# Joined sums and turned features in one 128-row buffer: one projection product per tile in four aggregating layers

### What does this kernel compute?

```python
def _sage_conv(x, src, dst, Wl, bl, Wr):             # first block, twice
    agg = jax.ops.segment_sum(x[src], dst, num_segments=N)
    return agg @ Wl.T + bl + x @ Wr.T
...
def _sage_mean(h, src, dst, W_self, W_neigh, b):     # last block, twice, each with a batch norm behind it
    msg_sum = jax.ops.segment_sum(h[src], dst, num_segments=N_NODES)
    deg = jax.ops.segment_sum(jnp.ones_like(dst, jnp.float32), dst, num_segments=N_NODES)
    h_neigh = msg_sum / jnp.maximum(deg, 1.0)[:, None]
    return h @ W_self.T + h_neigh @ W_neigh.T + b
```

### Which lines change?

The high sums (copied out by ScalarE) and the low sums are joined by VectorE into rows 0 to 63 of a new buffer `stack`; the transposed features go to its rows 64 to 127. The weights of the aggregate and of the node itself lie one above the other in `mats`, and one product per tile takes both. In the averaging layers the node's features are first multiplied by the degree, so that one multiplication by the inverse degree serves both terms. Projections alternate between two PSUM banks, and VectorE reads chunk c-1 after it has joined chunk c.

```diff
-                sp.dma_start(mats[D:2 * D, :, :], mats_in).then_inc(s_mats2, 16)
+                sp.dma_start(mats[D:2 * D, 0:len(MATS) - 1, :], mats_in[:, 1:len(MATS), :]).then_inc(s_mats2, 16)
...
+                    def join(c):
+                        dve.wait_ge(s_out, c + 1)
+                        v.scalar_tensor_tensor(by_tile(stack[0:D, c % 2, :]), blocks(c % 2)[D:2 * D, 0:TC, 0:P], 1.0 / LO_SCALE,
+                                               by_tile(high[:, c % 2, :]), ALU.mult, ALU.add).then_inc(s_rows, 1)
+
+                    def read(c):
+                        dve.wait_ge(s_z, c + 1)
+                        tiles = chunks[c]
+                        zc = z[:, tiles, :]
+                        pa = psum[0:P, 4 + c % 2, 0:TC * D].rearrange("p (t d) -> p t d", d=D)
+                        if mean:
+                            link(v.tensor_tensor(zc, pa, over_features(inv_deg[:, tiles], TC), ALU.mult))
+                            v.tensor_tensor(zc, zc, over_tiles(bias, TC), ALU.add).then_inc(s_zc, 1)
+                        else:
+                            v.tensor_tensor(zc, pa, over_tiles(bias, TC), ALU.add).then_inc(s_zc, 1)
...
+                    if mean:
+                        for tiles in chunks:
+                            v.tensor_tensor(z[:, tiles, :], h[:, tiles, :], over_features(deg[:, tiles], TC), ALU.mult)\
+                                .then_inc(s_count, 1)
                     for c in range(NC):
-                        dve.wait_ge(s_z, c + 1)
-                        zc = z[:, c * TC:(c + 1) * TC, :]
-                        pa = psum[0:P, 4, 0:TC * D].rearrange("p (t d) -> p t d", d=D)
-                        ps = psum[0:P, 5, 0:TC * D].rearrange("p (t d) -> p t d", d=D)
-                        if mean:
-                            link(v.tensor_tensor(zc, pa, over_features(deg[:, c * TC:(c + 1) * TC], TC), ALU.mult))
-                            link(v.tensor_tensor(zc, zc, ps, ALU.add))
-                            v.tensor_tensor(zc, zc, over_tiles(bias, TC), ALU.add).then_inc(s_zc, 1)
...
+                        join(c)
+                        if c >= 1:
+                            read(c - 1)
+                    read(NC - 1)
...
                     for c in range(NC):
                         act.wait_ge(s_agg, c + 1)
                         if c >= 2:
+                            act.wait_ge(s_rows, c - 1)
+                        act.activation(by_tile(high[:, c % 2, :]), blocks(c % 2)[0:D, 0:TC, 0:P], ACT.Copy).then_inc(s_out, 1)
+                        act.wait_ge(s_t, c + 1)
+                        if c >= 2:
                             act.wait_ge(s_z, c - 1)
-                        act.activation(agg[:, c % 2, :].rearrange("p (t q) -> p t q", q=P),
-                                       blocks(c % 2)[:, 0:TC, 0:P], ACT.Copy).then_inc(s_aggc, 1)
-                        act.wait_ge(s_t, c + 1)
-                        act.activation(hT[:, c % 2, :].rearrange("p (t q) -> p t q", q=P),
-                                       blocks(3)[0:D, 0:TC, 0:P], ACT.Copy).then_inc(s_tc, 1)
+                        act.activation(by_tile(stack[D:2 * D, c % 2, :]), blocks(3)[0:D, 0:TC, 0:P], ACT.Copy).then_inc(s_self, 1)
...
                     def project(c):
-                        pe.wait_ge(s_aggc, c + 1)
-                        pe.wait_ge(s_tc, c + 1)
-                        if c >= 1:
-                            pe.wait_ge(s_zc, c)
+                        pe.wait_ge(s_rows, c + 1)
+                        pe.wait_ge(s_self, c + 1)
+                        if c >= 2:
+                            pe.wait_ge(s_zc, c - 1)
                         for t in range(TC):
-                            node = slice(t * P, (t + 1) * P)
-                            cols = slice(t * D, (t + 1) * D)
-                            pe.matmul(psum[0:P, 4, cols], agg[:, c % 2, node], w_agg, start=True, stop=mean)
-                            last = pe.matmul(psum[0:P, 5 if mean else 4, cols], hT[:, c % 2, node], w_self,
-                                             start=mean, stop=True)
+                            last = pe.matmul(psum[0:P, 4 + c % 2, t * D:(t + 1) * D], stack[:, c % 2, t * P:(t + 1) * P], w,
+                                             start=True, stop=True)
                         last.then_inc(s_z, 1)
...
-                for name in ("L0_W1l", "L0_W2l", "S_neigh1"):
-                    w = mats[D:2 * D, MATS.index(name), :]
-                    act.activation(w, w, ACT.Copy, scale=1.0 / LO_SCALE).then_inc(s_wscale, 1)
...
-                            link(v.tensor_scalar(bound_col[:, 1:2], bound_col[:, 0:1], 1.0 / LO_SCALE, None, ALU.mult))
                             w = mats[:, MATS.index("S_neigh2"), :]
                             link(v.tensor_scalar(w[0:D], w[0:D], bound_col[0:D, 0:1], None, ALU.mult))
-                            link(v.tensor_scalar(w[D:2 * D], w[D:2 * D], bound_col[D:2 * D, 1:2], None, ALU.mult))
```

More of the change, by code:

```diff
@@ L51 @@
 assert sum(GCHUNK) == NT
-MATS = ["L0_W1l", "L0_W1r", "L0_W2l", "L0_W2r", "G_W1", "G_W2", "G_W3", "S_self1", "S_neigh1", "S_self2", "S_neigh2"]
+MATS = ["L0_W1l", "L0_W1r", "L0_W2l", "L0_W2r", "G_W1", "G_W2", "G_W3", "S_neigh1", "S_self1", "S_neigh2", "S_self2"]
 VECS = ["L0_b1", "L0_b2", "G_as1", "G_as2", "G_as3", "G_ad1", "G_ad2", "G_ad3", "G_b1", "G_b2", "G_b3",
@@ L97, in gnn @@
         deg = sb("deg", [P, NT], FP32)
+        inv_deg = sb("inv_deg", [P, NT], FP32)
         stat = sb("stat", [P, 4, NT], FP32)
@@ L436, in _, with sage_layer @@
                     act.activation(stat[:, 2, :], stat[:, 1, :], ACT.Sqrt).then_inc(s_std, 1)
[L438 to L447, removed]
+        def sage_layer(tag, h, stack, high, parts, scale, z, bias, w, mean, after_chunk=None, column_sums=None, loops=None):
+            s_scaled, s_high, s_split, s_count, s_t, s_self, s_agg, s_out, s_rows, s_z, s_zc, s_c = (sem(f"{tag}_{n}") for n in (
+                "features_scaled", "high_parts_ready", "parts_ready", "features_counted", "transposed", "self_rows_ready",
+                "aggregated", "high_sums_out", "sums_joined", "projected", "projection_read", "sage_chain"))
             s_sums = sem(f"{tag}_column_sums")
             s_less = None if loops is None else sem(f"{tag}_loops_removed")
+            own_rows = z if mean else h
             blocks = lambda half: psum[:, 2 * half:2 * half + 2, :].rearrange("p a b -> p (a b)")\
                 .rearrange("p (t q) -> p t q", q=128)
+            by_tile = lambda ap: ap.rearrange("p (t q) -> p t q", q=P)
+            chunks = [slice(c * TC, (c + 1) * TC) for c in range(NC)]
             with nc.Block() as block:
@@ L464, in _ @@
                     link = Chain(dve, s_c)
-                    for c in range(NC):
-                        tiles = slice(c * TC, (c + 1) * TC)
+                    def join(c):
[12 more added lines that the diff above has]
+                            v.tensor_tensor(zc, pa, over_tiles(bias, TC), ALU.add).then_inc(s_zc, 1)
+                        if column_sums is not None:
+                            dve.wait_ge(s_zc, c + 1)
+                            v.tensor_reduce(column_sums[:, c, :], zc.rearrange("p t d -> p d t"), AX.X, ALU.add).then_inc(s_sums, 1)
+                        if after_chunk is not None:
+                            dve.wait_ge(s_zc, c + 1)
+                            after_chunk(link, tiles)
+                    for c, tiles in enumerate(chunks):
                         if scale is None:
@@ L522, in spmm @@
                         if c >= 2:
-                            pe.wait_ge(s_aggc, c - 1)
+                            pe.wait_ge(s_rows, c - 1)
                         o = blocks(c % 2)
@@ L540, in transposes @@
                         if c >= 1:
-                            pe.wait_ge(s_tc, c)
+                            pe.wait_ge(s_self, c)
+                        if mean:
+                            pe.wait_ge(s_count, c + 1)
                         for t in range(TC):
-                            last = pe.transpose(blocks(3)[0:D, t, 0:P], h[:, c * TC + t, :], ident[0:P, 0:P])
+                            last = pe.transpose(blocks(3)[0:D, t, 0:P], own_rows[:, c * TC + t, :], ident[0:P, 0:P])
                         last.then_inc(s_t, 1)
                     def project(c):
-                        pe.wait_ge(s_aggc, c + 1)
-                        pe.wait_ge(s_tc, c + 1)
-                        if c >= 1:
-                            pe.wait_ge(s_zc, c)
+                        pe.wait_ge(s_rows, c + 1)
+                        pe.wait_ge(s_self, c + 1)
+                        if c >= 2:
+                            pe.wait_ge(s_zc, c - 1)
                         for t in range(TC):
-                            node = slice(t * P, (t + 1) * P)
-                            cols = slice(t * D, (t + 1) * D)
```

(42 more changed lines are left out.)

### What did one profiled run look like?

How to read it: one execution, slowest core, us unless ns; L and a number is a source line. 1 busy time by engine, 2 the same in 40 slices (tenths; PEclk the granted TensorE clock), 3 DMA queues, 4 the chain that set the end, 5 groups by cost and what they waited for, 6 DMA issues and landing times. The chain is left out here.

```text
span 2447.7 us, 35160 instructions
## 1 busy us (share of the span) xinstructions
PE 1842.0 (75%) x8796; PEld 902.9 (37%) x8797; DVE 1654.5 (68%) x4183; ACT 1236.4 (51%) x2387; POOL 1125.3 (46%) x1008
## 2 busy tenths in 40 slices
PE   2777777845787888788888885578957896788876
PEld 0222224532343444344444445233423343333544
DVE  9999992233565565565566553999599959995343
ACT  5777772112333333333333330589758975898111
POOL 3000000006666666666666641478747874787100
PEclk9999998866889898898899895799979996999877
DMA  1000001011111111111111112000000000000000
GB/s 62 0 0 0 0 0 65 1 38 33 29 28 33 28 28 33 28 29 31 29 28 31 31 15 99 1 0 1 1 1 1 1 1 1 1 0 13 1 1 14
DMA packets 28835, 44.96 MB, mean 18 GB/s; under 512 B 12401, under 2 KB 13407, under 8 KB 28635
## 3 DMA queue, kind: packets, MB, share of 16 engines
q0 software_dynamic: 17664, 18.12, 4.6%
q1 hardware_dynamic: 11096, 25.91, 2.9%
HBM read 36.60 MB, written 7.39 MB: 18 GB/s over the span
## 5 line engine op out<-in xcount | busy, mean ns | idle before, releaser
L761 POOL DMA_INDIRECT adj<-h_table,l_idx x544 | 562.7, 1034 | 329.0 <-issue 147.3
L951 DVE TENSOR_SCALAR adj<-adj,node_key 125x1024 f16<-125x1024 f16 x825 | 380.1, 503 | 366.2 <-remote 147.1
L1497 POOL TENSOR_TENSOR gat_ring<-gat_ring,adj 125x750 f32<-125x750 f32 (+2 forms) x375 | 503.4, 1342 | 213.8 <-ACT gat_ring L1553 209.6
L896 PE MATMUL psum<-adj,x_sb 125*128 125x512 f16 x1650 | 443.0, 415 | 41.2 <-DVE adj L951 40.9
L824 ACT ACTIVATE l_z<-psum 128x320 f32<-128x320 f32 x204 | 89.4, 438 | 570.0 <-remote 256.6
L1391 DVE SCALAR_TENSOR_TENSOR gat_ring<-x_sb,gat_node,psum 125x750 f32<-125x750 f32 (+2 forms) x375 | 319.4, 860 | 51.9 <-PE psum L1629 41.7
L1551 ACT ACTIVATE gat_ring<-gat_ring,gat_node 125x750 f32<-125x750 f32 (+2 forms) x375 | 304.2, 811 | 62.7 <-DVE gat_ring L1391 59.1
L1626 PE MATMUL psum<-gat_ring,gat_hx 125*65 125x500 f32 (+1 forms) x500 | 258.4, 611 | 66.8 <-POOL gat_ring L1497 66.0
L363 PE MATMUL psum<-col_hot,src_hot 128*128 128x500 bf16 x808 | 205.8, 376 | 97.1 <-DVE src_hot L292 76.5
L1553 ACT ACTIVATE gat_ring<-gat_ring 125x750 f32<-125x750 f32 (+2 forms) x375 | 271.7, 725 | 11.9
L896 PEld LDWEIGHTS psum<-adj,x_sb 125*128 125x128 f16 x1650 | 169.6, 105 | 241.3 <-DVE adj L951 59.5
(11 more groups left out here) (245 smaller groups left out, 2133.8 us busy)
## 6 DMA issues: line engine op xcount, KB each, us to landing
adj<-h_table,l_idx POOLq DMA_INDIRECT x544
adj<-key_table SPq DMA_DIRECT2D x33, 250.0 KB
adj_saved<-adj SPq DMA_DIRECT2D x1, 3840.3 KB
adj<-adj_saved SPq DMA_DIRECT2D x5, 768.1 KB
x_saved<-x_sb SPq DMA_DIRECT2D x2, 781.2 KB
x_sb<-x_saved SPq DMA_DIRECT2D x2, 781.2 KB
x_sb<-in_x SPq DMA_DIRECT2D x1, 781.2 KB
out<-x_sb SPq DMA_DIRECT2D x5, 156.2 KB
```

The lines of the kernel that those rows point to most:

```text
L761: pool.indirect_dma_start(out=to[:, t, :], out_offset=None, in_=table[:, :], in_offset=bass.IndirectOffsetOnAxis(ap=index[:, t:t + 1], axi ...
L896: last = pe.matmul(psum[:, 3 + t, :], h_parts[:, k, :], select[0:P, k % SELECTS, t * GE:(t + 1) * GE], start=(k == 0), stop=(k == NT - 1), ...
L951: v.tensor_scalar(select[0:P, k % SELECTS, :], keys, node_key[:, k:k + 1], None, ALU.is_equal).then_inc(s_sel, 1)
L1497: pool.tensor_tensor(slot, slot, adj[:, k, cols(c)], ALU.mult).then_inc(s["weight_ready"], 1)
```

### What were the times without the change?

| | |
|---|---|
| time, median of 3 runs (lowest to highest) | 2447.14 us (2442.11 to 2447.87) |
| profiled execution, its time / its span | 2449.45 us / 2447.7 us |
| mean granted TensorE clock, of full speed | 0.886 |
| TensorE products busy | 1842.0 us, 75% |
| VectorE busy | 1654.5 us, 68% |
| ScalarE busy | 1236.4 us, 51% |
| GpSimd busy | 1125.3 us, 46% |

### Did it help?

New time over old: 0.9721, so faster.

The kernel after took 2376.60 us (median of 4 runs, 2374.64 to 2380.97) against 2444.62 us for the kernel before (4 runs): a ratio of 0.9721, 95% interval 0.97 to 0.9741. It is 68.0 us faster. The range of 2389 to 2408 us was too slow.

What follows compares the result with a forecast made beforehand. TensorE was taken to set the pace inside aggregating layers. Savings of 28.7 us (16 chunks), 17.2 us (fifth chunks), 3.4 us (waits), 1.0 us (additions) and 0.5 us (batch norm) summed to 50.8 us; forecast 2397 us, range 2389 to 2408.

Steps and rivals of the forecast that it cites:

- the two feared turns: Aggregating layers: TensorE waits for each join (20 x 1.6 us) and falls to the lower clock, +109 us; slower 0.02.
- the predicted 50.8 us: Whole kernel: summed savings from projections, waits, the averaging layers' additions and two batch norm column operations, 50.8 us.
- the addition, put at 1.0 us: End of each averaging layer: one addition of 0.49 us and its gap leave, 1.0 us in all.

### Why was the prediction wrong?

**The main cause.** Before, each tile had a 128-row and a 64-row product, and TensorE changed its row count between any two of them. That cost more than the extra products. With the 64-row product filled up with zeros to 128 rows, and nothing else changed, the kernel before became 35.5 us faster (2418.45 to 2382.98 us on one chip), and ten products took 2.14 in place of 3.48 us. The change gained 68.0 us (2444.62 to 2376.60 us), so the removal of the row changes is about half of it; the halved number of products and the ends of the layers, below, make up the rest. Putting the five 128-row products ahead of the five 64-row ones gave nearly the same, 33.2 us, so the rows of a product are not the cost, but their change is: some 0.14 us each (1.34 us over nine or ten changes in a chunk). It was 0.36 us from product to product where the rows changed and 0.21 to 0.22 us where they did not; where they changed, a product's weight load started 0.35 us behind the product in front, where they did not, 0.16 us behind it. The Trainium skill, "TensorEngine Tiling (Array Packing)", section Key Properties, says that changing the tiling mode, not just the tile, drains TensorE. The later loads fit that, but that the change from 128 to 64 rows is such a change of mode, and that the lost time is a drain, no run here shows.

**What held.** The direction, and the place: inside the layers TensorE runs without a gap, so what it saves comes off the span. The first and the last block, of two aggregating layers each, shrank by 68.8 us in the traces. The join that the change adds on VectorE, estimated at 0.95 us, took 0.81 us and stayed hidden but for a pause of 0.19 us in the weight loads ahead of the last layer's fifth projection. Neither of the two feared turns came: TensorE waited for the joins no longer than that, and the last products of all four layers ran at the full clock (granted 1.00; from 2345.2 to 2347.8 us in the last).

**The step that failed** was "A product should cost the same 0.36 us with 128 rows as with 64, since the two kinds stand at the same spacing now". An even spacing of two kinds in turn says nothing of either kind alone: what both paid was the change between them. A 128-row product behind another took 0.21 us. The projections of the first four chunks in each of the four layers, 16 in all, lost 2.44 us each (3.48 to 1.04 us), not 1.8: 39.0 in place of 28.7 us.

**Three smaller terms** were missed in the same direction. The projections of the fifth chunks were put at 6.1 us before and 1.8 us after in every layer; they took 6.1 us in the last block but 6.0 and 5.6 us in the first, and 1.5 to 1.6 us after (two projections in 2.56 to 2.63 us, the first of them 1.04): 17.8 in place of 17.2 us. The two layers of the first block lost waits of 0.74 and 0.67 us that were not counted (1.4 us). And in the profile of before three aggregations met a fall of the granted clock to the lower level and took 1.66 us longer, 5.0 us in all; in the traces of the five other kernels, whose row count does not change with every product, no aggregation behind the first of a layer does. With these, the predicted 50.8 us becomes 50.8 + 10.3 + 0.6 + 1.4 + 5.0 = 68.1 us. The other 0.7 us of the 68.8 is the balance of smaller differences: the last layer's first aggregation took 8.91 in place of 9.83 us, while the addition, put at 1.0 us, shows as 0.4 us in the gaps ahead of the two batch norms' first products (2.9 to 2.7 us each).

**What the halved number of products was worth:** with every product of the new kernel issued twice, 49.2 us of the gain stayed, so some 18 us went. The rest, about 14 us (49.2 - 35.5), lies for the most part at the ends of the layers, 12.2 us over the four in the two traces: in the last one, TensorE took 11.8 us from the start of the fifth transposes to the batch norm's first product in the kernel before with its 64-row product widened (2343.65 to 2355.47) and 7.4 us in the new kernel with every product doubled (2334.84 to 2342.24), both with ten products a chunk. The wait of 1.72 us, the lower clock of the last products and one addition are gone there; what each of them is worth was not measured by itself. The second PSUM bank brings little of it: with one bank the new kernel took 2351.41 us, the ratio 0.9724 beside 0.9721, and its last layer's end was 1.2 us longer.

**What stays open.** That the row changes also bring the falls of the clock is what the traces suggest, but it is not shown. With the 64-row product widened, the projections account for about 30 of the 35.5 us (16 times 1.34 us, and 8.8 us in the fifth chunks, beside the trace of before); the other 5 us are as much as the three longer aggregations. But that trace is of another chip, the second chip has none of the kernel before, and the clock was not tried by itself.

### What carries over to other kernels?

When products of different row counts take turns on TensorE, fill the smaller up to the larger with zeros, or group them by row count (where each group has a PSUM bank of its own, as in the averaging layers here), before thinking of merging them: either alone took off about half of what the whole rewrite did, 35.5 and 33.2 of 68.0 us. Before a duration is carried over from a stream of mixed products to a uniform one, look in the trace for the same product behind its own kind; if there is none, give the estimate a wide side toward the gain. A bank added to remove a wait should be judged by who ends last at that place: here it took 1.2 us off the last layer's end, and then VectorE's reading, without a pause there, set that end; the time of the whole did not show it (ratio 0.9721 with two banks, 0.9724 with one).

### What was not expected of the hardware?

A 128-row float32 product with 125 weight columns and 64 moving columns took 0.21 us behind another such at the full clock, and 0.36 us behind a 64-row one. At the lower clock, 1.2 GHz, the spacings were 0.42 us (widened product, granted clock 0.53 from 2348 to 2353 us) and 0.61 us (kernel before, 0.51 from 2331 to 2337.3 us). Doubling the rows of a product with zeros cost nothing: 64-row products behind their own kind came 0.25 us apart, the widened ones 0.22 us.

The granted clock fell in stretches in which TensorE's records show no pause: in the kernel before it was 0.82 on average over the 9.5 us in which one of the three longer aggregations ran (8.57 us), behind a projection of 3.48 us, so a part of it ran at 1.2 in place of 2.4 GHz; in the kernel after, behind projections of 1.04 us, all aggregations but the first of a layer took 6.89 to 6.93 us.

One and the same wait did not always bring the lower clock. Behind a wait of 1.20 us the five products of the new kernel with one bank took 1.27 us in the third layer (granted clock 1.00) and 1.70 us in the fourth (0.72). Behind a wait of 1.72 us the five 128-row products that were put ahead of the 64-row ones took 2.26 us in the third layer (0.50) and 1.20 us in the fourth (1.00).
